# Idle-time matmuls, a reordered opening and a rebuilt latent-attention stage in a four-layer transformer tower

**Profile.** The page is one execution under the profiler, slowest core; times in us unless marked ns, Lnnn a source line. Parts: engine busy times, 40 slices in busy tenths (PEclk is TensorE's granted clock), DMA queues, the critical chain, the costliest instruction groups (busy, mean ns, idle before and its releaser), DMA issues. The chain is left out here.

```text
span 1276.2 us, 17500 instructions
## 1 busy us (share of the span) xinstructions
PE 1088.7 (85%) x6498; PEld 908.2 (71%) x6498; DVE 531.6 (42%) x1728; ACT 438.4 (34%) x1101; POOL 480.1 (38%) x513
## 2 busy tenths in 40 slices
PE   0478798979999899999989999997286899879898
PEld 0366687667786789987677689996175798666787
DVE  0032546657437420024644622004975443456431
ACT  0123224627437322215815732221521121146331
POOL 6620233545355323344535433332401423245330
PEclk9998798799999999999999999998776999879999
DMA  6810421011010112331020021323000014200210
GB/s 172 128 64 1 169 107 44 1 50 45 19 69 2 44 69 105 130 118 69 2 86 2 2 87 47 111 83 114 0 1 20 20 37 133 87 1 2 87 44 13
DMA packets 22739, 76.06 MB, mean 60 GB/s; under 512 B 3166, under 2 KB 8798, under 8 KB 22398
## 3 DMA queue, kind: packets, MB, share of 16 engines
q1 hardware_dynamic: 20732, 70.44, 17.3%
q10 hardware_dynamic: 578, 4.20, 0.8%
q0 software_dynamic: 1344, 0.30, 0.2%
HBM read 71.38 MB, written 3.54 MB: 59 GB/s over the span
## 5 line engine op out<-in xcount | busy, mean ns | idle before, releaser
L641 PE MATMUL bank<-xs,parts 128*128 128x512 f32 (+1 forms) x1800 | 381.1, 367 | 32.9 <-DVE xs L1405 8.5
L641 PEld LDWEIGHTS bank<-xs,parts 128*128 128x128 f32 x1800 | 303.9, 197 | 94.2 <-issue 20.2
L641 PE MATMUL bank<-wts,hid 128*128 128x192 f32 x1568 | 268.2, 331 | 14.5 <-DVE bias L1595 3.8
L641 PEld LDWEIGHTS bank<-wts,hid 128*128 128x128 f32 x1568 | 258.2, 192 | 24.2 <-issue 9.0
L1770 POOL TENSOR_SCALAR parts<-raw 128x1536 fp32r<-128x1536 f32 (+5 forms) x60 | 78.7, 1312 | 353.4 <-PE bank L641 140.8
L1772 POOL TENSOR_TENSOR parts<-raw,parts 128x1536 fp32r<-128x1536 f32 (+5 forms) x60 | 181.2, 3020 | 5.0
L1793 POOL TENSOR_SCALAR prob<-prob,rden 128x256 f32<-128x256 f32 x288 | 132.3, 478 | 95.3 <-DVE rden L1455 95.2
L1181 ACT ACTIVATE hid<-bank 128x512 f32<-128x512 f32 x120 | 70.5, 599 | 176.7 <-PE bank L641 176.2
L1783 POOL TENSOR_TENSOR rstd<-ve,neghalfs 128x2 f32<-128x2 f32 x40 | 28.1, 702 | 253.0 <-DVE ve L1344 134.9
L1494 DVE SCALAR_TENSOR_TENSOR x<-bank,cw,x 128x192 f32<-128x192 f32 x64 | 23.8, 413 | 182.7 <-PE bank L641 182.3
L641 PE MATMUL bank<-hid 64*128 64x256 f32 (+2 forms) x592 | 90.3, 427 | 9.3 <-ACT prob L1202 5.6
(11 more groups left out here) (242 smaller groups left out, 1262.7 us busy)
## 6 DMA issues: line engine op xcount, KB each, us to landing
raw<-in_T1m_up SPq DMA_DIRECT2D x8, 768.0 KB, 5.2
raw<-in_T3m_up SPq DMA_DIRECT2D x8, 768.0 KB, 5.2
wts<-in_T1m_down SPq DMA_DIRECT2D x8, 576.0 KB, 3.7
wts<-in_T3m_down SPq DMA_DIRECT2D x8, 576.0 KB, 3.7
bias_rows<-reltab SPq DMA_DIRECT2D x1, 3072.0 KB
bias<-bias_rows SPq DMA_DIRECT2D x2, 1536.0 KB, 12.3
raw<-in_T_q SPq DMA_DIRECT2D x4, 768.0 KB, 5.6
raw<-in_T_k SPq DMA_DIRECT2D x4, 768.0 KB, 5.3
```

The costliest lines, as they stand in the source:

```text
L641: return self.pe.matmul(out, lhsT, rhs, start=first, stop=last)
```

**Starting point.**

| | us |
|---|---|
| device time, median of 3 runs | 1278.4 (1272.5 to 1280.87) |
| the profiled execution: its own time | 1278.01 |
| the profiled execution: span of the core | 1276.2 |
| TensorE matmul busy | 1088.7 (85%) |
| TensorE weight load busy (overlaps) | 908.2 (71%) |
| VectorE busy | 531.6 (42%) |
| ScalarE busy | 438.4 (34%) |
| GpSimd busy | 480.1 (38%) |
| mean granted TensorE clock, share of full | 0.941 |

**Computes.**

```python
x_norm = rmsnorm(x, ln_w);  latent = silu(x_norm @ w_comp)            # 512 x 128
q, k, v = split(latent @ w_qkv)
q, k = rope(rmsnorm(q, qn_w)), rope(rmsnorm(k, kn_w))                 # per head of 16
q_f, k_f = elu(q) + 1, elu(k) + 1
params = (latent @ w_reso).reshape(Bx, Lx, H, 4)                      # two amplitudes, two phases
decay_rate = clip(0.3 + 0.65 * sigmoid(head_decay), 1e-5, 0.999);  dt = 1 - decay_rate
gate = clip(1.2 * sigmoid(sem_amp * ctx_amp * cos(sem_phase - ctx_phase) * temperature) - 0.1, 0.05, 0.95)
df = exp(cumsum(log(decay_rate)))
kv_states = cumsum(k_f v_f gate dt / (df + 1e-8)) * df;  z_states = cumsum(k_f dt / (df + 1e-8)) * df
out = (q_f . kv_states) / clip(q_f . z_states, 1e-5)
attn_out = rmsnorm(out) @ w_proj * silu(latent @ w_outgate)
```

**Modification.**

1. Opening: the pixel gather signals in two halves; each half is ordered, transposed, multiplied and added by itself, and the products of the two coarser levels with the fusion weight are formed before the pixels are there. The relative-bias table goes to DRAM once (12 x 512) instead of once for each of 128 partitions, stored and read in reversed order.
2. "Warm" products: in most settle steps, before the waits of the latent stage and of the random features, and once in each softmax attention without bias, TensorE multiplies the identity constant with the causal-mask constant (128 x 384, fp32) into a free bank that nobody reads: 70 such products in all, 13 of them in the latent stage.
3. Latent stage: parameters are multiplied first, sigmoids are formed as tanh, the decay terms and the norm gains times cos and sin are computed at the opening, q and k are rotated straight from PSUM before they are normalised (VectorE multiplies, GpSimd adds), the output gate's silu comes straight from PSUM. The gated values are formed by GpSimd instead of VectorE.
4. Decayed heads: queries are copied once without masks, and each head's scores contract over its own 32 rows instead of over 128 masked ones, two heads alternating; six copies instead of fifteen. The zero fills of two tensors move from this stage to the last T5 layer.

```diff
-        self.scratch = nc.dram_tensor("bias_rows", [P, H, 512], F32)
+        self.scratch = nc.dram_tensor("bias_rows", [H, 512], F32)
...
-        self.pe.wait_ge(self.sem["pixels_ordered"], self.at("pixels_ordered", 1))
+        tokens = lambda t, l: self.mm(b[1 + t][:, 0:D], c.yT[:, l, t * P:t * P + P], c.tok("WfT", l * D, l * D + D, 64),
+                                      l == 1, l == 0)
+        self.pe.wait_ge(self.sem["grids_copied"], self.at("grids_copied", 2))
+        for t in range(TILES):
+            for l in (1, 2):
+                tokens(t, l)
         for half in range(2):
+            self.pe.wait_ge(self.sem["pixels_ordered"], self.at("pixels_ordered", half + 1))
             for i in range(B):
                 at = (half * B + i) * 48
-                m = self.pe.transpose(b[6][0:48, i * SEQ + half * P:i * SEQ + half * P + P], c.g0r[:, at:at + 48], I)
-        m.then_inc(self.sem["patches_turned"], 1)
-        self.pe.wait_ge(self.sem["patches_copied"], self.at("patches_copied", 3))
-        self.mm(b[0][0:64, :], c.tok("W0T", parts=48), c.t0T, True, True).then_inc(self.sem["level_ready"], 1)
-        self.pe.wait_ge(self.sem["grids_copied"], self.at("grids_copied", 3))
-        for t in range(TILES):
-            out = tile_of(b[6:8], t)
-            for l in range(3):
-                m = self.mm(out, c.yT[:, l, t * P:t * P + P], c.tok("WfT", l * D, l * D + D, 64), l == 0, l == 2)
-            if t % 2:
-                m.then_inc(self.sem["tokens_ready"], 1)
+                m = self.pe.transpose(b[6][0:48, i * P:i * P + P], c.g0r[:, at:at + 48], I)
+            m.then_inc(self.sem["pixels_turned"], 1)
+            self.pe.wait_ge(self.sem["pixels_copied"], self.at("pixels_copied", half + 1))
+            self.mm(b[0][0:64, 0:SEQ], c.tok("W0T", parts=48), c.t0T[:, half * SEQ:half * SEQ + SEQ], True, True).then_inc(
+                self.sem["first_ready"], 1)
+            self.pe.wait_ge(self.sem["first_copied"], self.at("first_copied", half + 1))
+            for t in (half, 2 + half):
+                m = tokens(t, 0)
+            m.then_inc(self.sem["tokens_ready"], 1)
...
+            self.run_warm(self.warm[0], 3)
         if half == 0 or not self.opening:
             self.turn_half(half, ready, src)
+
+    def run_warm(self, n, bank):
+
+        c = self.c
+        for _ in range(n):
+            self.mm(c.bank[bank][:, 0:SEQ + P], c.const("ident"), c.const("causal"), True, True)
...
+        self.run_warm(13, 5)
         self.pe.wait_ge(self.sem["norm_ready"], self.at("norm_ready"))
-        for k in range(FCH):
-            if k >= 2 and k % 2 == 0:
-                self.pe.wait_ge(self.sem["turned_copied"], self.at("turned_copied", k // 2))
-            elif k >= 2:
-                self.pe.wait_ge(self.sem["turned_odd"], self.at("turned_odd", k // 2))
+        for n, k in enumerate(TURNS):
+            if n >= 2:
+                name = "turned_odd" if n % 2 else "turned_copied"
+                self.pe.wait_ge(self.sem[name], self.at(name, n // 2))
             for t in range(TILES):
-                m = self.pe.transpose(c.bank[6 + k % 2][:, t * P:t * P + P], src[:, t, k * P:k * P + P],
+                m = self.pe.transpose(c.bank[6 + n % 2][:, t * P:t * P + P], src[:, t, k * P:k * P + P],
...
+            if half == 0:
+                self.run_warm(self.warm[1], 4)
...
+                if not bias:
+                    self.run_warm(3, 7)
...
+    def decayed_scores(self, i):
+
+        c = self.c
+        b = i // H
+        if i >= SRING:
+            self.pe.wait_ge(self.sem["pt_copied"], self.at("pt_copied", i + 2 - SRING))
+        for kt in range(2):
+            cols, q = ahead(kt)
+            for j in range(2):
+                h = (i + j) % H
+                rows = slice((h % 4) * HEAD_PITCH, (h % 4 + 1) * HEAD_PITCH)
+                m = self.mm(c.bank[(i + j) % SRING][:, cols],
+                            c.l2keys[rows, h // 4, b * SEQ + kt * P:b * SEQ + kt * P + P],
+                            c.hids[rows, h // 4, b * SEQ + q.start:b * SEQ + SEQ], True, True)
+                if kt == 1:
+                    m.then_inc(self.sem["s_ready"], 1)
...
+        for i in range(0, n + 4, 2):
+            if i in (0, 4, 8):
+                self.pe.wait_ge(self.sem["turned_copied"], self.at("turned_copied", i // 4 - 2))
+                self.pe.wait_ge(self.sem["turned_odd"], self.at("turned_odd", i // 4 - 2))
             if i < n:
-                b, h = divmod(i, H)
-                if i >= SRING:
-                    self.pe.wait_ge(self.sem["pt_copied"], self.at("pt_copied", i - SRING + 1))
-                for kt in range(2):
-                    cols, q = ahead(kt)
-                    m = self.mm(c.bank[i % SRING][:, cols], c.l2keys[:, h // 4, b * SEQ + kt * P:b * SEQ + kt * P + P],
-                                c.hids[:, h, b * SEQ + q.start:b * SEQ + SEQ], True, True)
...
+                self.decayed_scores(i)
+            if i == 4:
+                self.pe.wait_ge(self.sem["values_gated"], self.at("values_gated"))
+            if i >= 4 and i % 4 == 0:
+                self.decayed_context(i // 4 - 1)
+            if i >= 6 and i % 4 == 2:
+                self.decayed_turn((i - 6) // 4)
...
+        self.run_warm(6, 3)
...
-        for i in range(2 * TILES):
-            t, j = divmod(i, 2)
-            if i >= 4 and j == 0:
-                self.pe.wait_ge(self.sem["lat_copied"], self.at("lat_copied", t - 1))
-            elif i >= 4:
-                self.pe.wait_ge(self.sem["lat_odd"], self.at("lat_odd", t - 1))
-            n = 2 * D if j == 0 else 2 * D + 48
-            self.mm(c.bank[i % 4][:, 0:n], c.latT[:, t * P:t * P + P], w[:, j * 2 * D:j * 2 * D + n], True,
-                    True).then_inc(self.sem["lat_ready"], 1)
+        latent = lambda t: c.latT[:, t * P:t * P + P]
+        for t in range(TILES):
+            m = self.mm(c.bank[7][:, t * 48:t * 48 + 48], latent(t), w[:, 3 * D:3 * D + 48], True, True)
+        m.then_inc(self.sem["par_ready"], 1)
+        for t in range(TILES):
+            self.mm(c.bank[2 * t][:, 0:2 * D], latent(t), w[:, 0:2 * D], True, True).then_inc(self.sem["qk_ready"], 1)
+            if t == 3:
+                self.pe.wait_ge(self.sem["qk_turned"], self.at("qk_turned", 1))
+                self.pe.wait_ge(self.sem["sq_ready"], self.at("sq_ready", 1))
+            self.mm(vo_bank(c, t)[:, 0:D], latent(t), w[:, 2 * D:3 * D], True, True)
+            self.mm(vo_bank(c, t)[:, D:2 * D], latent(t), w[:, 3 * D + 48:4 * D + 48], True, True).then_inc(
+                self.sem["vo_ready"], 1)
...
-            if k < 3:
-                for g in range(4):
-                    m = self.masked_copy(dst[:, 4 * k + g, :], bank, c.const("maskhead")[:, g:g + 1])
-            else:
-                m = self.plain_copy(keys[:, k - 3, :], bank)
-            m.then_inc(self.sem[done], 1)
+    def copy_latent(self, first, eng, copy, done, dst, keys):
+        c = self.c
+        for n in range(first, FCH, 2):
+            k = TURNS[n]
+            eng.wait_ge(self.sem["turned"], self.at("turned", n + 1))
+            copy(dst[:, k, :] if k < 3 else keys[:, k - 3, :], c.bank[6 + n % 2][:, :]).then_inc(self.sem[done], 1)
...
+        self.act.wait_ge(self.sem["par_ready"], self.at("par_ready", 1))
+        self.act.activation(c.par[:, :, :], c.bank[7][:, 0:TILES * 48].rearrange("p (t n) -> p t n", t=TILES), ACT.Tanh,
+                            scale=0.5).then_inc(self.sem["par_tanh"], 1)
+        for t in range(TILES + 1):
+            if t < TILES:
+                self.act.wait_ge(self.sem["qk_ready"], self.at("qk_ready", t + 1))
+                self.act.activation(c.mnq[:, t, :], c.bank[2 * t][:, 0:2 * D], ACT.Square).then_inc(self.sem["sq_ready"], 1)
+            if t == 2:
+                self.act.wait_ge(self.sem["arg_ready"], self.at("arg_ready", 1))
+                self.act.activation(c.cosv[:, :, :], c.arg[:, :, :], ACT.Sin, bias=c.lnbias[:, 1:2],
+                                    scale=-0.5 * float(np.pi)).then_inc(self.sem["cos_ready"], 1)
+            if t:
+                self.act.wait_ge(self.sem["vo_ready"], self.at("vo_ready", t))
+                bank = vo_bank(c, t - 1)
+                self.act.activation(c.vtmp[:, t - 1, :], bank[:, 0:D], ACT.Copy)
+                self.act.activation(c.ogate[:, t - 1, :], bank[:, D:2 * D], ACT.Silu).then_inc(self.sem["vo_copied"], 1)
+        self.act.wait_ge(self.sem["gate_arg"], self.at("gate_arg", 1))
+        self.act.activation(c.gate[:, :, :], c.amp[:, :, :], ACT.Tanh, scale=c.wide("temp")).then_inc(
...
+            self.dve.wait_ge(self.sem["sq_ready"], self.at("sq_ready", t + 1))
+            qk = heads_of(c.bank[2 * t][:, 0:2 * D])
+            v.tensor_tensor(heads_of(c.rot[:, t, :]), qk, per_head(c.cosw[:, t % 2, :, :]), ALU.mult)
+            v.tensor_tensor(heads_of(c.turn_part[:, t, :]), qk, per_head(c.sinw[:, t % 2, :, :]), ALU.mult).then_inc(
```

(140 more changed lines are left out.)

227 lines of the change are left out of this document (91 added, 136 removed).

**Predicted.** TensorE, busy for most of the span, was taken as the bound: its work, its standstills and the slow clock after them. Savings of 9 + 7 + 6 + 4 + 12 = 38 us off 1278.4 gave 1240 us, range 1220 to 1260.

**Effect.** The edit saved 3.5% of the run time.

| | before | after |
|---|---|---|
| device time, median of 4 runs, us | 1279.59 (1272.5 to 1280.87) | 1235.07 (1228.68 to 1236.58) |
| span of the profiled execution, us | 1276.2 | 1234.6 |
| mean granted TensorE clock | 0.941 | 0.968 |

The ratio of the two is 0.9651, 95% interval 0.9613 to 0.9689: the kernel is 3.5% faster. The forecast of 1240 us, and its range, hold the time. Step by step it fits much less well, as the stages show.

What follows compares the result with a forecast made beforehand.

Steps and rivals of the forecast that it cites:

- TensorE waits for the features of the latent stage, and this wait gets 9 us shorter: Latent stage: TensorE's 19.38 us idle shrinks by 9 us through gain pass removed, rotation halved, decay and table loads moved out.
- Six copies instead of fifteen, 7 us: Latent stage, turning: fewer copies and scores starting after the first two shrink 925.00 to 935.05 us by about 7.
- The heads (the 24 heads' causal products) save 6 us: Decayed heads: first scores, 5.72 us near half clock, cost half at full clock on 32 rows; all heads save about 6.
- at full clock: Decayed heads: the clock assumed for the 32-row scores, at which they cost half of 5.72 us.
- The opening saves 4 us: Opening: half of the chain from last ordered pixels to token products runs ahead, 4 us off.
- one wait of 8.8 us: Opening: VectorE's wait from the last ordered pixels to the token products, the basis of the 4 us saving.
- The warm products bring 12 us net outside the latent stage: Beyond the latent stage: stretches at clock 0.50, 0.54 and 0.70 come nearer 1.00, 12 us net.
- the 0.75 us forecast: Cost of one warm product at full clock; 70 cost 53 us, up to twice that at half clock, mostly in waits.
- Gated values on GpSimd, said to be late but hidden: Latent stage: GpSimd's values come late, but behind the first scores; no size given.

**Why the prediction was right on the time, and wrong in several of its steps.**

The forecast was 1240 us and the kernel took 1235.07 us. The main cause of the gain is shorter chains in two places, the opening and the latent stage, not the warm products: without the 70 warm products the kernel still takes 1248.95 us, a ratio of 0.9734 to the kernel before, where the whole change gives 0.9651. So about three quarters of the gain do not need them. In the trace without them the opening is 13.2 us and the latent stage with its norms 22.3 us shorter than before, and the rest together 5.4 us longer (13.8 and 16.0 us shorter with them). The warm products add 10 to 14 us.

- **TensorE waits for the features of the latent stage, and this wait gets 9 us shorter: right in direction and about right in size.** From the latent activation to the turning (TensorE's transposes of the features) it went from 31.3 to 19.5 us, 11.8 us. Without warm products the wait that was 19.38 us is 9.34 us. The forecast priced work taken out of the chain on q and k; from VectorE's first work on them to the turning 23.0 us became 14.8 us, 8.2 us. Another 3.6 us it did not name: VectorE starts on q and k 4.7 us behind the activation instead of 8.3 us, as before the change four scalings ahead of that took 8.01 us beside GpSimd's weight split and fills, and take 1.25 us now. No run takes the rebuilt chain apart, so what each of its edits is worth is not shown.
- **Six copies instead of fifteen, 7 us: right.** From the turning to the first score 10.05 us became 3.85 us, 6.2 us. Part of it is the clock: without warm products, at a granted clock of 0.59 instead of 1.00, it took 5.2 us.
- **The heads (the 24 heads' causal products) save 6 us: wrong, the sign too.** They take 31.1 us instead of 27.1 us. The step that failed took "at full clock" for granted for scores on 32 rows. The changed kernel's heads ran at a granted clock of 0.57. With the scores contracting over all 128 rows, and nothing else changed (so without the masks that keep one head of them, and with another output), the same stretch ran at 1.00 and took 25.7 us, though each score cost more work. The size would have held at the clock that was taken for granted: without any warm product the 32-row heads ran at 1.00 and took 22.1 us, 5.0 us less than before.
- **The opening saves 4 us: the direction was right, the size was missed by more than a factor of three (13.8 us).** Two terms were wrong. The chain behind the last pixels went from 14.1 to 5.6 us, 8.5 us, since 20 of the 24 entries of the token products now run ahead or for the first half. The forecast halved one wait of 8.8 us, which did fall to 4.5 us, and forgot the second of 3.3 us behind it, which is gone. And the smaller store was priced at nothing. With the 3 MB store put back alone, the last pixels are ordered 5.7 us later and the opening ends 6.0 us later. The trace of before had the sign of it: gathers landed 11.3 us (median) after their issue, with the DMA engines 71 to 83% busy from 20 to 60 us; once the store was small they landed after 2.4 us.
- **The warm products bring 12 us net outside the latent stage: the sum is near, the split is not.** Against the kernel before, all stretches but the opening and the latent stage save 11.8 us, which holds 3.7 us lost to zero fills. Against the kernel without warm products, in one trace of each, the same stretches save 17.2 us, and the latent stage loses 6.3 us, more than all of it in the slow heads. The steadiest part is the softmax attention of layer 1: 61.5 us, 66.6 us before and 71.1 us without warm products. One product costs 0.79 us on average (55.2 us for 70), near the 0.75 us forecast. The time at half clock fell from 152 to 80 us. The 13 in the latent stage end with the wait they fill; taking them out alone made that stage's step from the turning to the end of the heads 2.6 us longer, and the heads stayed slow. In the ratios, leaving out the 13 cost as much (0.9729) as leaving out all 70 (0.9734), so how the gain divides among them stays open.
- **The zero fills were left out of the sum.** Moved to the last T5 layer, they hold VectorE on the path for 2.8 us, and the clock dips behind it: 3.7 us. The Trainium skill, SBUF — State Buffer, section "Who interferes with whom", says that of a VectorE instruction in a two-port mode and a GpSimd instruction the one issued first blocks the other for its whole length. By that rule a fill of 2.66 us and one of 1.38 us could hold back a pair of scalings until both end, and the trace agrees: the pair lasts 3.37 us instead of 0.55 us, and 0.55 us again once the fills are moved away. That these scalings ran in such a mode is not shown by any trace.
- **Gated values on GpSimd, said to be late but hidden: right.** They end 4.5 us before the first product that reads them, and put back on VectorE the kernel takes 1235.44 us.

The total came so near by luck: the errors cancel. The opening gave 9.8 us more than forecast and the heads 10 us less; the wait for the features gave 2.8 us more, the turning 0.8 us less, and 2.0 us came from the norms ahead of the latent stage, which the forecast did not count.

What stays open: why the heads lose the clock. In the changed kernel, and in the four kernels that keep its 32-row scores and at least the other 57 warm products, they ran at half clock for 27.3 to 30.7 us; with 128 rows they ran at full clock. But with no warm product at all the 32-row scores ran at 1.00 too, in 22.1 us. So the rows matter in the changed kernel's surroundings, and are not the whole of it; each of these kernels has one trace, and the ratios of the changed kernel and the one with 128 rows (0.9651 and 0.9604) have intervals that overlap. What the engine did before differs: in the run without any, it waited 9.34 us ahead of the turning and the clock rose at 911.3 us, a microsecond before the first score; in the changed kernel it had risen at 879.9 us, and fell at 900.4 us, inside the heads. But this doesn't settle it: the kernel without the 13 alone waited 9.18 us in the same place, its clock rose just before the first score, and it lost the clock all the same, 3 us into the heads. The Trainium skill, TensorE: Matmul & The Clock Gate, section "What's actually happening", says that activity releases a throttle that is on by default. Taken alone, that rule would have the heads at full clock, with TensorE busy for 28.9 of their 31.1 us; the measured clock was 0.57, and the measurement decides. A version with 128-row scores, masked keys kept right, wasn't tried.

**What to carry to other kernels.**

Price a transfer by what else lands in the same time: a store that nobody waits for can hold back the small gathers that everyone waits for, and the sign of it is the time from issue to landing of the others (11.3 us here, 2.4 us once the store was small). When TensorE's work is cut by using fewer rows, look at the granted clock of that stretch in the new trace before counting the gain. Compare a stage in several traces before crediting it: a stage with the same code took 54.2 us in one and 60.5 us in another. When an operation is moved out of a critical stage, look at which engine pair it holds up where it arrives: these fills cost 3.7 us in a norm's short chain and nothing measurable where VectorE had slack.

**What the runs showed of the hardware that was not expected.**

- Scores on 32 rows, two heads alternating between row groups, cost 0.92 us for eight entries at full clock where 128-row scores cost 1.57 us; but the stretch of 31.1 us that they fill ran at a granted clock of 0.57 with TensorE busy for 28.9 us, and with 128 rows the same stretch ran at 1.00. With 32 rows and no warm products it ran at 1.00 too, in 22.1 us.
- Indirect gathers that GpSimd issues every 1.25 us landed after 11.3 us (median; 11.4 us with the store alone put back) while a 3 MB store kept the DMA engines at 71 to 83%, and after 2.4 us without it. GpSimd's own pace didn't change.
- Matmuls with constants that nobody reads, in waits, took the time at half clock from 146 to 80 us and gave back 10 to 14 us of device time for 55.2 us of additional busy time.
